# Attention products with the values issued in two stretches, key tiles 0 and 1 one slot earlier

**Profile.** One profiled execution on the slowest core, in us unless ns is written; L12 is line 12 of the kernel. 1 busy time (PEld: TensorE's weight loads), 2 busy tenths in 40 slices (PEclk: granted clock), 3 DMA queues, 4 the chain that ended last, 5 costly groups with the idle time before them and its releaser, 6 DMA issues.

```text
span 1629.6 us, 31029 instructions
## 1 busy us (share of the span) xinstructions
PE 1565.3 (96%) x10038; PEld 1006.4 (62%) x10038; DVE 1246.5 (76%) x3374; ACT 976.0 (60%) x2968; POOL 1332.7 (82%) x1257
## 2 busy tenths in 40 slices
PE   4889999999999999999999999999999999999995
PEld 2456666666666666666666666666666666666663
DVE  4678787788778787777868878678877879777763
ACT  2356665665656666566656666566666666556662
POOL 1578898888888898887988889888888888888883
PEclk9799999999999999999999999999999999999997
DMA  2322122212322213211222212221232221322220
GB/s 68 105 64 59 47 75 73 59 45 57 86 56 54 59 51 87 58 49 52 75 69 53 58 46 73 76 59 44 59 82 54 59 59 48 84 77 55 66 54 7
DMA packets 78911, 100.30 MB, mean 62 GB/s; under 512 B 19360, under 2 KB 37024, under 8 KB 78752
## 3 DMA queue, kind: packets, MB, share of 16 engines
q1 hardware_dynamic: 77200, 97.36, 22.6%
q10 hardware_dynamic: 1552, 0.95, 0.2%
HBM read 27.99 MB, written 2.10 MB: 18 GB/s over the span
## 4 chain that ended last, share of the span: by engine, by line
PE 72%; DVE 18%; POOL 6%; issue 2%; ACT 1%; DMA 1%; SPq 0%; POOLq 0%; DVEq 0%; ACTq 0%
PE bank L593 26%; PE bank L614 12%; PE bank L500 9%; PE bank L625 8%; PE bank L496 7%; POOL probs L989 5%; DVE negmax L1280 3%; PE bank L598 2%; DVE probs_t L1294 2%; DVE negmax L1275 2%; PE bank L636 2%; PE bank L718 1%; PE bank L490 1%; DVE p L1265 1%; PE bank L526 1%
## 5 line engine op out<-in xcount | busy, mean ns | idle before, releaser
L989 POOL TENSOR_SCALAR probs<-probs,linv 128x256 f32<-128x256 f32 (+3 forms) x1024 | 1117.7, 1103 | 227.1 <-DVE linv L1303 221.7
L797 ACT ACTIVATE probs<-bank,negmax 128x256 f32<-128x256 f32 (+3 forms) x1024 | 533.7, 526 | 515.6 <-DVE negmax L1280 407.8
L593 PE MATMUL bank<-heads 96*128 96x128 f32 (+3 forms) x2048 | 671.3, 440 | 1.9 <-issue 1.9
L1280 DVE TENSOR_REDUCE negmax<-bank 128x1 f32<-128x128 f32 (+2 forms) x768 | 366.6, 504 | 163.3 <-PE bank L601 99.3
L593 PEld LDWEIGHTS bank<-heads 96*128 96x128 f32 x2048 | 319.9, 191 | 169.0 <-issue 140.6
L614 PEld LDWEIGHTS bank<-ident,probs 128*128 128x128 f32 x2560 | 288.4, 141 | 170.9 <-issue 126.5
L614 PE MATMUL bank<-ident,probs 128*128 128x128 f32 x2560 | 385.6, 273 | 7.9 <-ACT probs_t L812 3.2
L797 ACT ACTIVATION_READ_ACCUMULATOR probs<-bank,negmax 128x1 f32 x1024 | 203.3, 199 | 0.0
L1294 DVE COPY probs_t<-bank 128x512 f32<-128x512 f32 (+2 forms) x384 | 179.2, 494 | 1.7 <-PE bank L614 1.7
L812 ACT ACTIVATE probs_t<-bank 128x128 f32<-128x128 f32 (+2 forms) x384 | 159.4, 453 | 1.8 <-PE bank L614 1.8
L1275 DVE TENSOR_REDUCE negmax<-bank 128x2 f32<-128x512 f32 x128 | 87.7, 686 | 57.7 <-PE bank L598 57.5
(11 more groups left out here) (163 smaller groups left out, 1828.4 us busy)
## 6 DMA issues: line engine op xcount, KB each, us to landing
heads<-heads SPq DMA_DIRECT2D x768, 64.0 KB, 2.0
wcs_s<-in_wc SPq DMA_DIRECT2D x32, 256.0 KB, 2.8
wcw_s<-in_wc SPq DMA_DIRECT2D x32, 256.0 KB, 2.7
heads<-k_out SPq DMA_DIRECT2D x128, 64.0 KB, 2.0
wq_s<-in_wq SPq DMA_DIRECT2D x32, 144.0 KB, 2.5
heads<-m_ck SPq DMA_DIRECT2D x32, 128.0 KB, 2.0
x_all<-in_x SPq DMA_DIRECT2D x8, 256.0 KB, 4.2
wp_s<-in_wp SPq DMA_DIRECT2D x32, 64.0 KB, 2.0
```

The source lines that it names most:

```text
L593: pe.matmul(o[:, at:at + w], qh[:, h * T + qt * 128:h * T + w], (k1h, kwh)[a][:, h * T:h * T + w], start=(at == 0), stop=False)
L797: m = act.activation(probs[:, p + at:p + at + w], s_bank[S_BANK[n]][:, at:at + w], ACT.Exp, bias=negmax[:, r:r + 1], accum_out=lsum[:, i:i ...
L989: m = pool.tensor_scalar(cols, cols, linv[:, i + j:i + j + 1], None, ALU.mult)
L1280: m = dve.tensor_reduce(negmax[:, r:r + 1], src[:, at:at + w], axis=AX.X, op=ALU.max, negate=True)
```

**Starting point.**

| | before |
|---|---|
| median of 3 runs (us) | 1631.17 (1629.53 to 1633.3) |
| profiled execution, its own time (us) | 1631.37 |
| its span (us) | 1629.6 |
| mean granted TensorE clock | 0.984 |
| PE busy (us) | 1565.3 (96%) |
| DVE busy (us) | 1246.5 (76%) |
| ACT busy (us) | 976.0 (60%) |
| POOL busy (us) | 1332.7 (82%) |
| share of the chain that ended last | PE 72%, DVE 18%, POOL 6% |

**Task.**

```python
x = x + 0.5 * ffn(layernorm(x))          # x: 8 x 512 x 128, f32
x = x + attn(layernorm(x))
x = x + 0.5 * ffn(layernorm(x))
# attn, 16 heads, values of 32 columns per head:
a1 = softmax(causal(q @ k1.T * scale)) @ v1      # latent keys
a2 = softmax(q @ ks.T * scale) @ vs              # 32 chosen keys
a3 = softmax(causal(q @ kw.T * scale)) @ vw      # window keys
out = (g0 * a1 + g1 * a2 + g2 * a3) @ w_proj
```

**Patch.**

`weighted_values` takes the key tiles that it handles. Tiles 0 and 1 of a = 1 go to slot 5, those of a = 0 to slot 15 (behind the product that starts the bank); tiles 2 and 3 stay in slots 6 and 16. Both calls have the same waits. After the last iteration the four tiles stay together.

```diff
-            def weighted_values(a, it):
+            def weighted_values(a, it, tiles):
                 for d in (True, False):
                     pe.wait_ge(s_ev[d], it * (NS // 2) + (a + 1) * NS // 4)
                 pe.wait_ge((s_v1, s_vw)[a], it + 1)
                 v = (v1, vw)[a]
-                for k in range(NT):
+                for k in tiles:
                     for h in range(HG):
                         m = pe.matmul(o_bank[32 * h:32 * h + 32, k * 128:T], ...
-                if a == 1:
+                if a == 1 and tiles[-1] == NT - 1:
                     m.then_inc(s_o, 1)
...
                 if n == PV_OLD:
                     if not now.first:
-                        weighted_values(1, it - 1)
+                        weighted_values(1, it - 1, (2, 3))
                     chosen_scores(now)
...
-                if n == PV_NEW:
-                    weighted_values(0, it)
+                if n == PV_OLD - 1 and not now.first:
+                    weighted_values(1, it - 1, (0, 1))
+                if n in (PV_NEW - 1, PV_NEW):
+                    weighted_values(0, it, ((0, 1), (2, 3))[n - PV_NEW + 1])
...
-            weighted_values(1, ITERS - 1)
+            weighted_values(1, ITERS - 1, (0, 1, 2, 3))
```

**Predicted.** The prediction took TensorE to bound the kernel and added 12.5 us for 63 new stretches at 0.2 us, less 2 us of saved waits, to 1631.2 us: about 1641.5 us, range 1632 to 1647 us.

**After the run.** Change in run time: +0.95%.

The kernel became slower: a median of 1646.67 us (1645.28 to 1647.68, 4 runs) against 1630.72 us (1629.53 to 1633.3, 4 runs) beside it, 15.95 us more; the ratio is 1.0095, with a 95% interval of 1.0078 to 1.0113.

A forecast was written before the change was run, and what follows sets the result against it.

The forecast's parts named there:

- What bounds it: TensorE, busy 96% of the span and without gaps around both places; other engines' gains count only where TensorE waits for them.
- The two ends of a stretch: Full-width work beside narrow products in slots 5 and 15: 0.2 us per new stretch, 63 times, about 12.5 us.
- way in: Start of the four transposes to start of the narrow products: 0.53 us against 0.43, about 0.1 us to enter.
- inside: The narrow products' own duration when one stretch becomes two: no product or column removed, no cost counted.
- way out: Scores of 512 columns after narrow products: 0.96 us to the next instruction against 0.86 elsewhere, 0.10 us to leave.
- What the even spread saves: Transposes' waits of 7.9 us for copies and scaling, mostly near the batch work: 2 us taken as saved.
- Copies done in time: Copies that the earlier stretch needs were expected to be done in time, as a rule; no cost counted.
- The sum: Whole kernel: 1631.2 + 12.5 - 2, about 1641.5 us; chance of slower 0.78.
- The other side: Switch paid once per product group, split adds nothing, half of the transposes' 7.9 us goes: 1627 us; chance of faster 0.10.

**Why the prediction was right in direction, and short in size.**

**The main cause.** The split makes TensorE change 63 times more between narrow products (32 output rows each, four heads side by side) and full-width work (96 or 128 rows) and back, and each pair of changes costs it about 0.32 us. TensorE sets the pace, so these 20 us show in the time, less some 3.6 us of its stops that are gone with the more even order: 1646.67 against 1630.72 us. The proof is a kernel with the first set alone (the products of a = 0) split, whose second stretch stood directly ahead of other narrow products: 1631.69 us, no difference that shows. With the same set split into just as many stretches between full-width work the kernel took 1637.35 us, against 1631.11 before in those runs.

**What bounds it: right.** The prediction said that TensorE has no gaps where the change acts, and that other engines count only where it waits for them. Its busy time rose by 17.5 us, the span of the profiled execution by 16.3. The time itself, 1646.67 us, lies 0.3 us inside the upper bound of the range of 1632 to 1647 us, so the range held by little: the sum had too small a cost, and too small a saving that made up for a part of it.

**The two ends of a stretch: right in kind, too small in size.** The prediction priced a stretch at 0.2 us: 0.1 to enter, 0.10 to leave. Averaged over the trace of the changed kernel, from the start of one group of products to the start of the next, the parts are:

| part of the additional stretch | predicted | measured |
|---|---|---|
| way in: full-width work to narrow products | 0.1 | 0.09 (0.53 for 0.44 us) |
| inside: two stretches against one | 0 | 0.14 (1.64 + 0.79 for 2.29 us; 1.64 + 0.675 for 2.18) |
| way out: the work after the narrow products | 0.10 | 0.10 (0.97 for 0.87 us with scores behind; 0.055 in the 7 of 63 with four 128-column transposes behind) |

The step that failed is the term inside, which the prediction put at nothing: it read the way out only in the row of the scores that follow, and took the products' own duration to split without loss. At 0.14 us a stretch, 63 times, this makes 8.6 us that the sum of 12.5 us lacks. Most of it is a part of the way out: the 16 products of tiles 2 and 3 take 0.79 us to the next work where full-width work follows, and 0.675 us where narrow work does, so 0.11 us pass before full-width work starts. It could have been read ahead of the change. The old set took 2.29 us in slot 16, where full-width scores follow, and 2.18 us in slot 6, where narrow products do (the chosen scores, L636):
```profile
847.50 2.36 PE L625 MATMUL bank<-probs_t,vw 128*32 128x512 f32 x32
849.68 1.04 PE L636 MATMUL bank<-heads,ksh 96*32 96x512 f32 x8
```

The Trainium skill's page "TensorEngine Tiling (Array Packing)", section "Key Properties", states that a change of tiling mode, and not a mere change of tile, drains TensorE. This case's trace agrees: the 0.11 us appear only where the width changes.

**What the even spread saves: right for the transposes, and more beside them.** The prediction took 2 us of the transposes' 7.9 us of waits as saved. The page of the changed kernel lists 6.8 us, only 1.1 less, but 1.25 us of these are one wait that ends at 92.09 us, before the first split product starts at 93.51. From the first product that starts a bank to the last one, the transposes' waits fell from 5.0 to 2.7 us: every fourth iteration a stop behind the mask's product is gone. The same place before and after (start, length, engine, line, operation, count, idle before):
```profile
297.50 0.22 PE L601 MATMUL bank<-mask_b,ident_b 128*128 128x128 bf16 x1
298.06 0.63 PE L614 MATMUL bank<-ident,probs 128*128 128x128 f32 x4 [0.34 <-ACT probs_t L808]
```
```profile
298.27 0.22 PE L601 MATMUL bank<-mask_b,ident_b 128*128 128x128 bf16 x1
298.47 0.63 PE L614 MATMUL bank<-ident,probs 128*128 128x128 f32 x4
```
About 1.1 us more went at the transposes of `m_latn` (L538), which every fourth iteration started 0.58 us after the group ahead of them and now start after 0.43. These stops are too short for the page's list of waits, and the prediction had no term for them. With the first set alone split the page's waits of the transposes fell by 2.3 us (to 5.6), with the second alone by nothing (7.8).

**Copies done in time: right.** The products with the values waited for copies 0.8 us in all, before and after. With the unsplit sets a slot earlier, and no additional stretch, the kernel took 1633.19 us, 2.1 us more than the 1631.11 beside it, and the transposes waited longer (10.8 us); the place is not the main cause.

**The sum.** From the start of the first product that starts a bank to the start of the last one, the changed kernel's trace is 16.8 us longer (1510.18 for 1493.41 us). The 62 additional stretches in it cost 20.3 us by the parts above, and the stops that are gone are worth 3.6 us, which leaves 16.7. The rest of the span is 0.5 us shorter. With the first set alone split the same part of the trace is 6.55 us longer: 31 stretches at 10.3 us, less 3.8 us of the same stops. That accounts for the 6.2 us of this half; with the second set (a = 1) alone split the kernel took 10.1 us more, and no waits of the transposes were gone. The prediction's 12.5 us less 2 were thus some 8 us too few in cost and some 1.6 us too few in saving.

**The other side.** The prediction's strongest way to a faster kernel was that the change of width is paid once for each group of products and not for each stretch. The traces show it paid in every stretch: each of the 63 additional ways in took 0.09 us more than the way to full-width work.

**What to carry to other kernels.**

On a saturated TensorE, count how often the program goes from products of 32 output rows to full-width ones and back, about 0.32 us for a pair of changes here, before splitting such products for an even load; the more even load was worth 3.6 us in this kernel, against 20 us of changes. If they must be split, put each part next to other products as narrow, where it cost nothing that showed (1631.69 against 1631.11 us). When a stretch is priced from a trace, compare the same products with either kind of successor: a part of the way out hides in their own duration.

**What the runs showed of the hardware.**

TensorE's loads of weights do not run ahead across a change of width. In the kernel after, the load starts at most 0.03 us ahead of its product at all 168 changes to narrow products and all 168 back; in the 31 places where one kind of narrow products follows another it starts 0.11 us ahead. The timeline of PE's weight loads in the kernel after (start, length, count, idle before): the scores behind a narrow stretch, a narrow stretch with the full-width products behind it, and scores behind full-width work. Their products start at 832.30, 833.91, 834.70 and 839.02 us.
```profile
832.30 0.52 PEld L593 LDWEIGHTS bank<-heads 96*128 96x128 f32 x4 [0.62 <-issue]
833.91 0.59 PEld L625 LDWEIGHTS bank<-probs_t,v 128*32 128x32 f32 x16 [0.17 <-issue]
834.70 0.97 PEld L558 LDWEIGHTS bank<-m_xk,m_xn 128*128 128x128 f32 x8 [0.20 <-issue]
838.91 0.30 PEld L593 LDWEIGHTS bank<-heads 96*128 96x128 f32 x2
```
The last load starts 0.11 us ahead of its products; ahead of the first three no weights were loaded for 0.62, 0.17 and 0.20 us, and they start with theirs. The same view where narrow products follow narrow ones, in the kernel with the second stretch ahead of the projections (which start at 830.60 us):
```profile
829.93 0.59 PEld L625 LDWEIGHTS bank<-probs_t,v 128*32 128x32 f32 x16 [0.17 <-issue]
830.50 0.24 PEld L648 LDWEIGHTS bank<-wcs_s,selb 128*32 128x32 f32 x8
```
Here the load runs 0.10 us ahead again. Counted from the start of the same 16 products, the next load starts after 0.57 us (830.50) where narrow products follow and after 0.79 us (834.70) where full-width ones do, 0.22 us later. That is about the whole way out: 0.11 us until the full-width products start, and 0.10 us that they then take longer. So leaving a narrow stretch seems to be one delay of the next load, seen in two rows. That the second part is the load itself was read from these rows; no run took the load away.
